# A full-height matmul behind each maxima matmul, ahead of the first attention unit

## The chip, the cores and the metric

The kernel runs on one core of one Trainium2 chip. The metric is the device time of one execution in microseconds (us). A core has five engines with queues of their own: TensorE (PE, matmuls; its weight loads are shown apart as PEld), VectorE (DVE), ScalarE (ACT), GpSimd (POOL) and SyncE (SP, which issues the DMAs here). They meet through semaphores. TensorE has a granted clock, which the profile shows as a share of full speed: 1.00 is 2.4 GHz, 0.50 is 1.2 GHz.

## The reference

The input x (4 x 1024 x 256) is layer-normalised to xn. From xn come two results: `s`, a global attention with 16 heads of 16 features over 1024 positions, and `g`, the SiLU of two layers of local attention and feed-forward over the same tokens. The output is `x + s * g`. Only the global attention is touched here:

```python
qkv = jnp.einsum('bld,ed->ble', x, w_qkv)
q, k, v = jnp.split(qkv, 3, axis=-1)          # 16 heads of 16 features, q and k turned by rope
scores = jnp.einsum('blhd,bmhd->bhlm', q, k) * scale
attn = jax.nn.softmax(scores, axis=-1)
out = jnp.einsum('bhlm,bmhd->blhd', attn, v).reshape(B, L, D)
return jnp.einsum('bld,ed->ble', out, w_out)
```

## The kernel before

The kernel has four parts that follow each other: `prepare_tokens` (normalisation, q, k and v, to about 138 us of the profile), `global_attention` (to about 852 us), the two local layers (to about 2306 us) and the final combination.

`global_attention` works through 32 units of two heads each. A unit has 1024 queries and 1024 keys per head. The softmax needs each query's largest score first, so the scores are computed twice: once as *maxima matmuls* (line 552), whose 128 x 512 results DVE reduces to one maximum per row (line 672), and once in turned form for the exponentials (line 579, with the maxima as two more rows of the operands). A head's operands lie in half of the partitions: q and k in three parts of 16 features (48 rows) and two rows of maxima (50 rows). Head j starts at partition 64 j. So a maxima matmul uses 48 of the 128 rows of the array and a score matmul 50, and two of them on different heads can run side by side.

Within a unit PE goes through 8 key tiles. Each half of a tile has two score matmuls of one head, two maxima matmuls of the other head (for the units to come, written between the scores), and then the value products of line 595: 4 matmuls of 256 columns that read all 128 rows and write 32 columns of the array each. Such a matmul of plain f32 leaves two records, so a half tile shows 8 of them. ACT turns the scores into exponentials (line 740), DVE takes the maxima. The products of a unit's last tile are done at the start of the next unit, where 16 records follow each other.

Before the first unit there is a stage of its own, which the change touches: all 32 maxima matmuls of unit 0 (`half_maxima`, twice), then the turn of its maxima (`turn_maxima`, line 571, after POOL has split them), then the first 16 maxima matmuls of unit 1. Each maxima matmul writes one of three PSUM banks and waits until DVE has taken what was there (`bank_free`). The two matrix rows of maxima go through a DMA (line 438) into the operands of unit 0, and the unit's first score matmul waits for them. The bank `ps_o`, into which the value products add, is not used until unit 0.

PE's queue is in program order; nothing reorders this stage. DVE, ACT, POOL and SP have their programs written out by hand in the same way.

Of the kernel before, what the change touches and what calls it, by code (L numbers as in the profile page):

```python
# [21 lines left out]
P = 128  # L22
# [5 lines left out]
CH = 512  # L28
# [304 lines left out]
def global_attention(nc, wt, ident_in, qs_dram, ks_dram, v_dram, stored, o_dram):  # L333

    with ExitStack() as ctx:
# [10 lines left out]
        q_st, k_st = zip(*[[sb(f"{n}_st{u}", [2 * BLOCK, L], F32R) for n in "qk"] for u in range(NB)])  # L346
# [13 lines left out]
        ps_o = ps("ps_o", [P, CH])  # L360
# [33 lines left out]
        def side(e):  # L394

            return 1 - e // 2 % 2

        def rows(j, n):
            return slice(BLOCK * j, BLOCK * j + n)

        def bank(base, use):
            return ps_m[((base if isinstance(base, int) else LEAD) + use) % M_BANKS]
# [8 lines left out]
        with nc.Block() as block:  # L411
# [130 lines left out]
            def _(pe):  # L542
                def bank_free(base, use):

                    if not isinstance(base, int) or base + use >= M_BANKS:
                        pe.wait_ge(m_used, base + use + 1 - M_BANKS)

                def maxima_scores(base, use, u, qt, j, h):

                    bank_free(base, use)  # L550
                    r = rows(j, TERMS)
                    nc.tensor.matmul(bank(base, use)[:, :], q_st[u][r, qt * P:(qt + 1) * P],  # L552
                                     k_st[u][r, h * CH:(h + 1) * CH], start=True, stop=True).then_inc(m_ready, 1)

                def operands_in(i, u):
                    if isinstance(i, int) and i == 0:
                        pe.wait_ge(k_ones, 2 * (u + 1))
                    pe.wait_ge(qk_in[u], LOADS * i + LOADS)

                def half_maxima(base, k, i, u, half):  # L560

                    if half == 0:
                        operands_in(i, u)
                    for n in range(HALF):
                        maxima_scores(base, k + n, u, 4 * half + n // 4, side(n), n % 2)

                def turn_maxima(n, base, use):

                    pe.wait_ge(split_done, n + 1)
                    bank_free(base, use)  # L570
                    nc.tensor.transpose(bank(base, use)[0:4 * TILES, 0:P], max_hl[:, :, :, :].rearrange("p a b c -> p (a b c)").bitcast(F32),
                                        ident[:, :]).then_inc(m_ready, 1)
# [83 lines left out]
                for half in range(2):  # L656
                    half_maxima(0, HALF * half, 0, 0, half)
                pe.wait_ge(ident_loaded, 16)
                turn_maxima(0, 0, 2 * HALF)
                half_maxima(0, USES, 0, 1, 0)  # L660
                body(0, True, False)
                for i in range(1, ITERS - 1):
# [1179 lines left out]
```

## Time and profile before

| | us |
|---|---|
| time, median of 3 runs | 2377.13 |
| lowest and highest of these | 2373.54, 2531.95 |
| the profiled execution: its time | 2383.68 |
| the profiled execution: span on the core | 2381.8 |
| stage ahead of unit 0, first to last maxima matmul | 152.3 to 183.7 |
| unit 0, first score matmul to the last of its products | 185.3 to 222.4 |

Mean granted TensorE clock 0.965 over the span. The table counts from the first instruction of the span. An engine's busy time says that instructions of it were under way; for PE, matmuls overlap in the array, and a matmul's time includes the time for which it waits on its own weight load. A granted clock of 0.50 doubles the time that the columns of a matmul take to pass.

### The profile page before, as it was taken

What the parts mean: (1) busy time and instruction counts of PE and PEld (TensorE: products, weight loads), DVE (VectorE), ACT (ScalarE), POOL (GpSimd) and SP (SyncE); (2) the same over time, 40 slices, a digit from 0 to 9 for tenths busy, and PEclk for the clock granted to TensorE, in tenths of its full rate; (3) what the DMA queues carried; (4) which work ended last, traced back from release to release, by engine and by line L of the source; (5) the groups of instructions that cost most, each with busy time, mean ns of one, the idle gap of its engine ahead of it and who ended that gap; (6) DMA issues with size and microseconds to landing.
All of it is one profiled execution on the core that took longest, in us unless ns stands there. A gap on an engine that the chain in (4) does not pass through costs nothing. (4 is left out here: it accounts for less than half of the span.)

```text
span 2381.8 us, 43599 instructions
## 1 busy us (share of the span) xinstructions
PE 2225.1 (93%) x14624; PEld 1298.1 (55%) x14624; DVE 1682.3 (71%) x3809; ACT 1379.1 (58%) x2538; POOL 595.1 (25%) x482
## 2 busy tenths in 40 slices
PE   7969999999999978899999999899999999999968
PEld 4533333333333346666667667567667666666534
DVE  6677999999999736666666656666657657666336
ACT  2215888888888855556456546546546556555321
POOL 4411200000000034333333334234233333323000
PEclk9966999999999998999999999999999999999989
DMA  4584222212221010000000000000100000000016
GB/s 156 179 243 128 55 64 64 64 55 64 64 59 53 19 47 1 1 1 1 0 0 0 0 0 26 1 9 1 35 1 2 0 0 0 0 0 0 1 47 180
DMA packets 71927, 96.42 MB, mean 40 GB/s; under 512 B 13884, under 2 KB 49168, under 8 KB 71696
## 3 DMA queue, kind: packets, MB, share of 16 engines
q1 hardware_dynamic: 71808, 94.78, 13.3%
q8 instruction: 81, 1.33, 0.2%
q14 instruction: 38, 0.31, 0.0%
HBM read 60.67 MB, written 39.49 MB: 42 GB/s over the span
## 5 line engine op out<-in xcount | busy, mean ns | idle before, releaser
L672 DVE TENSOR_REDUCE maxima<-ps_m 128x1 f32<-128x512 f32 x1024 | 629.5, 682 | 30.4 <-PE ps_m L552 26.5
L740 ACT ACTIVATE probs<-ps_st 128x1024 f32<-128x1024 f32 x512 | 520.8, 1024 | 171.8 <-PE ps_st L579 152.6
L552 PE MATMUL ps_m<-k_st,q_st 48*128 48x512 f32 x1024 | 398.3, 472 | 19.8 <-DMA k_st<-ks 15.9
L1278 ACT ACTIVATE l_probs<-l_probs,l_neg_max 128x256 f32<-128x256 f32 x512 | 254.1, 497 | 217.8 <-DVE l_neg_max L1414 217.8
L579 PE MATMUL ps_st<-q_st,k_st 50*128 50x512 f32 x1024 | 373.3, 450 | 1.9 <-DMA q_st<-max_rows 1.5
L595 PE MATMUL ps_o<-probs,v_st 128*32 128x256 f32 x4096 | 327.4, 398 | 0.1
L1414 DVE CUSTOM_DVE_ANT_1 l_probs<-ring,l_mask 128x256 f32<-128x256 f32 x384 | 140.1, 421 | 182.3 <-PE ring L1092 181.8
L579 PEld LDWEIGHTS ps_st<-q_st,k_st 50*128 50x128 f32 x1024 | 157.2, 189 | 198.0 <-issue 176.5
L1257 ACT COPY p_turned<-ring 128x512 f32<-128x512 f32 x256 | 139.8, 595 | 161.2 <-PE ring L1052 161.2
L1011 POOL TENSOR_SCALAR clipped<-sumsq 128x16 f32<-128x16 f32 x64 | 16.1, 252 | 765.8 <-DVE sumsq L1391 765.8
L552 PEld LDWEIGHTS ps_m<-k_st,q_st 48*128 48x128 f32 x1024 | 169.3, 193 | 52.8 <-DVE maxima L672 30.9
L1013 POOL TENSOR_TENSOR inv_norm<-clipped,halves 128x16 f32<-128x16 f32 x64 | 187.5, 2930 | 5.3
L595 PEld LDWEIGHTS ps_o<-probs,v_st 128*32 128x32 f32 x4096 | 84.8, 109 | 173.2 <-ACT probs L740 110.6
L1473 DVE SCALAR_TENSOR_TENSOR hidden<-ffn,b_l,gate 128x512 f32<-128x512 f32 x96 | 72.1, 751 | 147.2 <-PE ffn L1106 134.1
L1064 PE MATMUL l_ps_o<-p_turned,v_ring 128*64 128x128 f32 x2048 | 150.8, 285 | 25.1 <-ACT p_turned L1257 24.3
L1106 PE MATMUL ffn<-hidden,w_l 128*128 128x512 f32 x384 | 172.6, 600 | 0.0
L1426 DVE TENSOR_SCALAR l_probs<-l_probs,l_inv_total 128x256 f32<-128x256 f32 x512 | 167.6, 390 | 4.5
L1064 PEld LDWEIGHTS l_ps_o<-p_turned,v_ring 128*64 128x64 f32 x2048 | 109.4, 138 | 89.8 <-ACT p_turned L1257 43.8
L1052 PE MATMUL ring<-l_ident,l_probs 128*128 128x128 f32 x1024 | 142.8, 280 | 14.3 <-DVE l_probs L1426 14.3
L1106 PE MATMUL ffn<-f_high,w_high 128*128 128x512 f32 x352 | 148.1, 421 | 5.7 <-DVE f_low L1464 5.6
L1015 POOL TENSOR_TENSOR rope_a<-rope_a,rope_b 128x1024 f32<-128x1024 f32 x64 | 151.6, 2368 | 0.0
L1021 POOL TENSOR_TENSOR qk_n<-rope_a,inv_norm 128x1024 f32<-128x1024 f32 x64 | 124.8, 1949 | 83.0 <-PE ring L1076 72.7
(150 smaller groups left out, 3812.8 us busy)
## 6 DMA issues: line engine op xcount, KB each, us to landing
qs<-split SPq DMA_DIRECT2D x16, 512.0 KB, 3.5
ks<-split SPq DMA_DIRECT2D x16, 512.0 KB, 5.1
q_st<-qs SPq DMA_DIRECT2D x64, 128.0 KB, 2.5
k_st<-ks SPq DMA_DIRECT2D x64, 128.0 KB, 3.2
o<-o_sb SPq DMA_DIRECT2D x32, 256.0 KB, 2.4
x_in<-in_L_attn_x_dram SPq DMA_DIRECT2D x8, 512.0 KB, 5.7
v<-v_sb SPq DMA_DIRECT2D x16, 256.0 KB, 4.7
q_st<-qs SPq DMA_DIRECT2D x64, 64.0 KB, 2.9
```

What stands on the lines that cost most here:

```text
L552: nc.tensor.matmul(bank(base, use)[:, :], q_st[u][r, qt * P:(qt + 1) * P], k_st[u][r, h * CH:(h + 1) * CH], start=True, stop=True).then_in ...
L579: mm = nc.tensor.matmul(ps_st[j][:, h * CH:(h + 1) * CH], k_st[u][r, kt * P:(kt + 1) * P], q_st[u][r, h * CH:(h + 1) * CH], start=True, st ...
L595: mm = nc.tensor.matmul(ps_o[r:r + 32, q], v_st[:, kt, 2 * u + j, :], probs[:, kt % 4, j, h * CH + q.start:h * CH + q.stop], start=(kt == ...
L672: nc.vector.tensor_reduce(maxima[:, par, side(e), tile + e // 4, e % 2:e % 2 + 1], bank(base, k + e)[:, :], AX_X, ALU.max).then_inc(m_used, 1)
L740: nc.scalar.activation(probs[:, kt % 4, j, :], ps_st[j][:, :], ACT.Exp, scale=float(G_DIM) ** -0.5).then_inc(exp_done, 1)
L1013: nc.gpsimd.tensor_tensor(inv_norm[:, :], clipped[:, :], halves[:, :], ALU.pow).then_inc(inv_done, 1)
L1015: nc.gpsimd.tensor_tensor(rope_a[:, :, :], rope_a[:, :, :], rope_b[:, :, :], ALU.add).then_inc(added, 1)
L1052: mm = nc.tensor.transpose(ring[(PT + p) % 2][:, (2 * j + s) * P:(2 * j + s + 1) * P], probs[:, 2 * p + j, s * P:(s + 1) * P], wt.ident[:, :])
L1064: mm = nc.tensor.matmul(ps_o[j * HDIM:(j + 1) * HDIM, p * P:(p + 1) * P], v_ring[:, slot, head * HDIM:(head + 1) * HDIM], p_turned[:, p % ...
L1106: mm = nc.tensor.matmul(ffn[bank][:, :], a, b, start=(n == 0), stop=(n == len(operands) - 1))
L1278: nc.scalar.activation(probs[:, head, :], probs[:, head, :], ACT.Exp, bias=neg_max[:, head:head + 1], scale=-1.0, accum_out=total[:, head: ...
L1426: ins = nc.vector.tensor_scalar(probs[:, head, :], probs[:, head, :], inv_total[:, head:head + 1], None, ALU.mult)
```

## The change

One line is added in `half_maxima`. After each of the 48 maxima matmuls of the stage ahead of the first unit there is one more matmul: its stationary operand is 128 columns of `k_st[0]`, its moving operand 256 columns of `k_st[0]`, both over all 128 partitions, in the same data type as the maxima matmul, and the result goes to the first half of `ps_o`. It waits for no semaphore and sets none. Its result is never read: the first value product of unit 0 starts the bank afresh. Nothing is removed.

```diff
                     for n in range(HALF):
                         maxima_scores(base, k + n, u, 4 * half + n // 4, side(n), n % 2)
+
+
+                        nc.tensor.matmul(ps_o[:, 0:CH // 2], k_st[0][:, 0:P], k_st[0][:, 0:CH // 2], start=True, stop=True)
```

The place on PE is the start of the stage ahead of unit 0, right after the branch into `global_attention`. Names are those of the kernel; line 571 of before is line 574 now. PE before:

```order
L541 UNCONDITIONAL_BRANCH
L552 MATMUL ps_m<-k_st,q_st 128x512 x32
L571 MATMUL ps_m<-g_ident,max_hl 32x128
L552 MATMUL ps_m<-k_st,q_st 128x512 x16
L579 MATMUL ps_st<-q_st,k_st 128x512
```

And PE at the start of the same stage now:

```order
L541 UNCONDITIONAL_BRANCH
L552 MATMUL ps_m<-k_st,q_st 128x512
L568 MATMUL ps_o<-k_st 128x256
L552 MATMUL ps_m<-k_st,q_st 128x512
L568 MATMUL ps_o<-k_st 128x256
L552 MATMUL ps_m<-k_st,q_st 128x512
```

The 32 maxima matmuls in a row are now 32 pairs, and so are the 16 behind the turn; a maxima matmul's wait for its bank stands behind the added matmul of the pair before.

The second place on PE is the end of the first 32 and the turn of the maxima, as it stands now:

```order
L552 MATMUL ps_m<-k_st,q_st 128x512
L568 MATMUL ps_o<-k_st 128x256
L574 MATMUL ps_m<-g_ident,max_hl 32x128
L552 MATMUL ps_m<-k_st,q_st 128x512
L568 MATMUL ps_o<-k_st 128x256
```

One added matmul stands between the last maxima matmul of unit 0 and the turn; the queues of the other engines hold the same instructions as before.

## Rows read from the trace of the kernel before

**Rows 1.** The page, span in 40 slices of 59.5 us, tenths.
```profile
PE   7969999999999978899999999899999999999968
PEclk9966999999999998999999999999999999999989
```

**Rows 2.** Busy time by stretch; columns in the first line.
```profile
core 0: us, PE busy (x) PEld busy (x) DVE busy (x) ACT busy (x) POOL busy (x), PEclk, DMA share, GB/s
...
155.00:171.00 16.00, 16.00 (x28) 7.67 (x27) 16.00 (x28) 0.00 (x0) 1.46 (x7) 0.50 1.10 262
...
183.70:185.20 1.50, 0.03 (x1) 0.00 (x0) 0.98 (x2) 0.00 (x0) 0.00 (x0) 0.50 0.61 153
...
185.20:190.00 4.80, 4.71 (x20) 2.90 (x21) 3.91 (x7) 3.01 (x4) 0.00 (x0) 0.50 0.44 22
...
190.00:220.00 30.00, 30.00 (x170) 9.94 (x169) 18.10 (x30) 14.16 (x14) 5.35 (x4) 0.50 0.53 170
...
223.00:224.00 1.00, 1.00 (x8) 0.61 (x4) 0.76 (x2) 0.47 (x2) 0.00 (x0) 0.71 0.00 0
```

**Rows 3.** Timeline of PE ahead of unit 0: start, us, instruction, idle before and releaser.
```profile
152.30 1.19 PE L552 MATMUL ps_m<-k_st,q_st 48*128 48x512 f32 x3 [15.93 <-DMA k_st<-ks]
154.50 17.53 PE L552 MATMUL ps_m<-k_st,q_st 48*128 48x512 f32 x29 [1.01 <-DVE maxima L672]
...
174.19 1.23 PE L552 MATMUL ps_m<-k_st,q_st 48*128 48x512 f32 x3
...
185.25 0.79 PE L579 MATMUL ps_st<-q_st,k_st 50*128 50x512 f32 x1 [1.52 <-DMA q_st<-max_rows]
```

**Rows 4.** Timeline of DVE in the same stage.
```profile
153.75 19.22 DVE L672 TENSOR_REDUCE maxima<-ps_m 128x1 f32<-128x512 f32 x32
...
175.02 9.65 DVE L672 TENSOR_REDUCE maxima<-ps_m 128x1 f32<-128x512 f32 x16 [0.44 <-PE ps_m L552]
```

**Rows 5.** Groups at half clock: busy, mean ns; two ahead of unit 0, one inside.
```profile
L552 PE MATMUL ps_m<-k_st,q_st 48*128 48x512 f32 x48 | 27.9, 783 | 17.3 <-DMA k_st<-ks 15.9 <-DVE maxima L672 1.4
L552 PEld LDWEIGHTS ps_m<-k_st,q_st 48*128 48x128 f32 x48 | 13.2, 286 | 31.5 <-DVE k_st L713 16.1 <-DVE maxima L672 15.1 <-issue 0.2
...
L595 PE MATMUL ps_o<-probs,v_st 128*32 128x256 f32 x116 | 15.8, 633 | 0.0
```

**Rows 6.** Timeline of PE, units 0 and 1.
```profile
194.29 1.08 PE L595 MATMUL ps_o<-probs,v_st 128*32 128x256 f32 x8
195.30 0.79 PE L579 MATMUL ps_st<-q_st,k_st 50*128 50x512 f32 x1
195.30 0.79 PE L552 MATMUL ps_m<-k_st,q_st 48*128 48x512 f32 x1
...
207.25 1.08 PE L595 MATMUL ps_o<-probs,v_st 128*32 128x256 f32 x8
...
220.54 1.93 PE L595 MATMUL ps_o<-probs,v_st 128*32 128x256 f32 x16
...
228.09 0.64 PE L595 MATMUL ps_o<-probs,v_st 128*32 128x256 f32 x8
...
234.25 0.64 PE L595 MATMUL ps_o<-probs,v_st 128*32 128x256 f32 x8
```

**Rows 7.** Timeline of PE in a local layer: full-height matmuls at half clock.
```profile
899.37 0.63 PE L1039 MATMUL ps_q<-wqkv_high,h_low 128*128 128x512 f32 x1
899.79 0.63 PE L1039 MATMUL ps_q<-wqkv_high,h_high 128*128 128x512 f32 x1
```

**Rows 8.** Busy time by stretch around these, and around an earlier pause of PE.
```profile
900.00:902.00 2.00, 2.00 (x6) 1.52 (x6) 1.74 (x10) 1.93 (x7) 0.00 (x0) 0.50 0.00 0
...
903.00:904.00 1.00, 1.00 (x9) 0.86 (x9) 0.44 (x1) 0.53 (x2) 0.00 (x0) 1.00 0.00 0
...
75.00:76.00 1.00, 0.00 (x0) 0.00 (x0) 0.33 (x1) 0.86 (x2) 0.33 (x1) 1.00 1.05 347
...
77.00:78.00 1.00, 1.00 (x2) 0.34 (x1) 0.00 (x0) 0.00 (x0) 0.43 (x2) 0.50 0.29 97
```

## The prediction

> **What bounds the kernel now.** I read the page's slices first. PE is busy in nearly all of them, and its clock is full or nearly so except in the slices from about 120 to 240 us [rows 1]. So the place to look at is the clock around the start of the global attention. The table by stretch gives it: through the stage ahead of unit 0 PE and DVE are both busy without a break (16.00 of 16.00 us), at a clock of 0.50; unit 0 then runs at 0.50 too, for 30 us with PE busy 30.00; the clock rises at about 223.5 us [rows 2]. The reader should see that PE was never idle in those 30 us and still had half the clock.
>
> In the stage itself the timeline says who sets the pace. DVE's 32 reductions take 19.22 us with no idle time between them, 0.60 each, and the 16 behind them 9.65, again 0.60 each [rows 4]. PE's 28 matmuls after the first of the long row follow at the same 0.60, since each waits for a bank from DVE [rows 3]. A maxima matmul's 512 columns need less: two 512-column matmuls of the same data type that follow each other densely at half clock start 0.42 us apart (899.79 less 899.37) [rows 7]; I use 0.43. So PE has 0.17 us to spare per maxima matmul, while its mean record of 783 ns only shows it waiting for its weight load [rows 5]. The end of the stage is a DMA: PE is idle for 1.52 us until the rows of maxima have landed, and unit 0 starts at 185.25 [rows 3].
>
> In unit 0 PE is the bound: from one group of products to the next a half tile takes (207.25 - 194.29)/6 = 2.16 us at half clock, and in unit 1 (234.25 - 228.09)/5 = 1.23 at the full one [rows 6]. What the change could be worth stands here: 0.93 us per half tile, not in the stage that it edits.
>
> **The change: the added work.** There are 48 added matmuls. The trace has none of 256 columns in this data type over all rows. I take half of the 512-column step, 0.21 us, as its columns are half. A pair then needs 0.43 + 0.21 = 0.64 us of PE at half clock, against DVE's 0.60. DVE's cover is nearly enough and then gone: the fourth maxima matmul starts at 154.50 [rows 3], the last of the 32 starts 28 pairs later, at 154.50 + 28 x 0.64 = 172.4, its record lasts 0.78 [rows 5] and DVE's last reduction 0.60, which gives 173.8; before, DVE ended at 153.75 + 19.22 = 172.97 [rows 4]. That is +0.8 us. Behind it stand the turn of the maxima, the DMA of the rows and with it unit 0. The second 16 pairs need 16 x 0.64 = 10.2 us; started 0.8 later than 174.19 [rows 3] they end at 185.2, inside the 1.52 us that PE now waits for the DMA, which moves by at most 0.8 too. So the added work costs **+0.8 us**. The wait for a bank now stands behind an added matmul, but nothing else is queued there. No DMA and no other queue is moved.
>
> The bounds of this price: below, nothing, when the clock is full and a pair needs about half, well under DVE's 0.60. Above, nothing overlaps and a pair takes whole records, 0.783 for the maxima matmul and 0.633 for one of 256 columns [rows 5]: 1.42 us. Then the first row ends at 154.50 + 28 x 1.42 + 0.78 + 0.60 = 195.6, +22.7, and the second at 174.19 + 22.7 + 16 x 1.42 = 219.6, which is +34.4 against 185.25. I take 0.8, because the dense row of full-height matmuls [rows 7], each with a full-height weight load of its own, is the nearest to what is added, and its loads cost it nothing.
>
> On the loads there is a rule that speaks against the change. The Trainium skill (TensorE: Matmul & The Clock Gate, Part 3: Packing small matmuls) says that a weight load overlaps matmuls in flight only when its row group is another one; a full-height load shares rows with every neighbour. By that rule each pair would also pay two loads, 2 x 0.286 us [rows 5], or 1.21 us, and unit 0 would start at 154.50 + 28 x 1.21 + 1.38 - 172.97 = 16.8 us late for its maxima and about 25 us late in all. The row disagrees: full-height loads stand between full-height matmuls 0.42 us apart.
>
> **The change: the clock.** What decides is whether the new mix raises the clock, and whether that lasts. For the rise I compare what PE did. Unit 0's mix is score and maxima matmuls of two heads side by side, 50 + 48 of 128 rows at the same moment, and then full-height products, half of the time [rows 6]: 30 us of it did not raise the clock [rows 2]. The clock rose only when 16 records of products stood in a row, 220.54 to 222.4 [rows 6]. In a local layer it rose under full-height matmuls with nothing between them: 0.50 at 900 to 902, 1.00 at 903 [rows 8]. The new mix is 0.43 us of 48 rows, alone, and 0.21 us of 128. It fills less of the array than unit 0's mix, which failed. So I expect 0.50 to stay in the stage.
>
> Should it rise all the same, I expect it to be lost before it pays. At full clock DVE's 0.60 sets the pace, and PE would be idle for some 0.28 of each 0.60; then come the 1.5 us of idle PE [rows 2], and then the first two tiles of unit 0, where no products stand yet and PE waits for DVE and ACT. A pause of this kind took the clock earlier: PE idle at 75 to 76 us, and 0.50 at 77 [rows 8].
>
> So unit 0 keeps its half clock and rises where it did. **Sum:** +0.8 on the profiled execution's 2383.68 is 2384.5. The median of the runs shown is 6.55 lower, so I forecast 2377.13 + 0.8 = **2378 us**. The runs and the profiled one spread from 2373.5 to 2383.7; I take 2374 to 2385 as this case's own range.
>
> **Rivals.**
>
> *The clock rises in the stage and holds through unit 0.* For it: PE then has no idle time at all for 17 us, and the products of rows 6 show that full height counts for something. Against it: rows 2 and the pause above. It would save 14 of the 16 half tiles, from two steps ahead of 194.29 to 220.54 [rows 6], 14 x 0.93 = 13.0, and of the 16 records of 1.93 us about 0.8 (8 take 1.08 at half clock and 0.64 at full [rows 6]): 13.8. The first two tiles save nothing, as DVE sets them. 2377.1 - 13.8 = **2363 us**. The Trainium skill (TensorE: Matmul & The Clock Gate, The HAM clock gate) states the rule behind this rival: "the default state is throttled, and activity releases the throttle". By that rule, read as busy time, the time is 2363; the trace has 30 us of busy PE at 0.50 against that reading [rows 2]. Chance 0.10.
>
> *The rise at the end of unit 0 is missed.* It came once, at a short stretch that may be met or not, and the change moves that stretch by about a microsecond. Then unit 1 runs at half clock as well: 16 x 0.93 = 14.9, 2378 + 14.9 = **2393 us**, slower than before. It decides from the point where the 16 products no longer raise the clock. For it: the margin cannot be seen in one trace. Against it: the three times shown don't lie 15 us apart, except for the highest. Chance 0.18. Two or more units missed would be 2408 and up, 0.04 more.
>
> *The added matmuls don't overlap.* Between the two prices above, 25 to 34 us: **2402 to 2411 us**. For it: the maxima matmul's load waits for its bank, so it can't start early. Against it: rows 7. Chance 0.07.
>
> *The added matmul does nothing*, as it would if it hid wholly behind DVE: 2377, inside the forecast.
>
> **How the numbers follow.** The forecast has 0.58; the rival with the held clock 0.10; one unit missed 0.18; more units 0.04; no overlap 0.07; and 0.03 for something not thought of, on either side. The range reaches from the held clock, 2363 less 4 for the spread, to one missed unit, 2393 and 6 for the spread: **2359 to 2399**. That leaves out about 0.14. Two per cent of 2377, which is about what a measurement of this kernel can tell from no change, is 47.5 us; none of the priced cases reaches it. Faster by more 0.02, within 0.94, slower by more 0.04.
>
> **What the changed profile would show.** Right: in the stage the maxima matmuls of unit 0 follow each other at about 0.64 us, DVE has small gaps between reductions, the clock is 0.50 to the end of unit 0, and a half tile there takes 2.16 us. Wrong on the clock: a granted clock of 1.00 before 185 us, and half tiles of 1.23 us in unit 0 from the third tile on. Wrong on the price: maxima matmuls 1.2 us or more apart and unit 0 starting 20 us later. Wrong on the place of the rise: half tiles of 2.16 us in unit 1. What would make the whole forecast wrong is a clock that rises under a mix that fills less of the array than unit 0's does.

## The result and the profile after

The changed kernel takes **2405.4 us** (median of 4 runs, 2399.47 to 2411.14); the kernel before took 2376.44 on the same chip. The ratio is 1.013, with a 95% interval of 1.0092 to 1.0169: slower by 1.3%. One of the four runs of before took 2531.95 us in a slower state of the chip and is left out of the ratio, which is therefore not that of the two medians (1.012). The forecast was 2378 us with a range of 2359 to 2399, and about no change. It was wrong: what happened is the rival to which I had given 0.07, added matmuls that don't overlap.

The profiled execution took 2399.47 us, with a span of 2397.7. The page's slices show the same picture as [rows 1], shifted a little.

```profile
PE   7979999999999988899999999999999999999968
...
PEclk9965999999999999999999999999999999999989
```

PE is still busy in every slice, and the low clock is where it was. A busy share of nine tenths hides what has changed, since a matmul's record runs on while it waits for its weights. The timeline of PE shows it (start, us, instruction); the last line is unit 0's first score matmul.

```profile
163.96 0.79 PE L552 MATMUL ps_m<-k_st,q_st 48*128 48x512 f32 x1
164.68 0.58 PE L568 MATMUL ps_o<-k_st 128*128 128x256 f32 x1
165.19 0.79 PE L552 MATMUL ps_m<-k_st,q_st 48*128 48x512 f32 x1
165.91 0.58 PE L568 MATMUL ps_o<-k_st 128*128 128x256 f32 x1
...
216.04 0.79 PE L582 MATMUL ps_st<-q_st,k_st 50*128 50x512 f32 x1
```

A pair takes 165.19 - 163.96 = 1.23 us, not 0.64. From a maxima matmul to the added one it is 0.72 us, of which its 512 columns are 0.43; from the added one to the next maxima matmul 0.51, of which its 256 columns are 0.21. So each of the two changes leaves 0.30 us without columns. Unit 0 starts at 216.04 instead of 185.25 [rows 3], and it no longer waits for the DMA of the maxima: the queue of pairs ends last. The weight loads say where the 0.30 us lies.

```profile
163.96 0.28 PEld L552 LDWEIGHTS ps_m<-k_st,q_st 48*128 48x128 f32 x1 [0.22 <-issue]
164.68 0.29 PEld L568 LDWEIGHTS ps_o<-k_st 128*128 128x128 f32 x1 [0.44 <-issue]
165.19 0.28 PEld L552 LDWEIGHTS ps_m<-k_st,q_st 48*128 48x128 f32 x1 [0.22 <-issue]
```

Each load starts at the moment at which its own matmul's record starts, after the columns of the matmul ahead have passed; none starts beside that matmul. "Issue" means that nothing which the profile shows held it. A load and the columns behind it fill the whole distance: 0.28 + 0.43 = 0.71 of the 0.72 us, and 0.29 + 0.21 = 0.50 of the 0.51. So the 0.30 us is about one load of 128 columns that nothing covers. To the last hundredths it can't be read, since the ends of matmuls are modelled (the maxima matmul's record ends at 164.75, after the start of the load at 164.68); the distances between starts give the sum.

DVE, which set the pace before without a gap [rows 4], now waits. Its timeline and, behind it, its waits over 155 to 216 us (us in total, times, longest):

```profile
164.79 0.69 DVE L675 TENSOR_REDUCE maxima<-ps_m 128x1 f32<-128x512 f32 x1 [0.54 <-PE ps_m L552]
166.02 0.69 DVE L675 TENSOR_REDUCE maxima<-ps_m 128x1 f32<-128x512 f32 x1 [0.54 <-PE ps_m L552]
```

```profile
DVE maxima L675 <- PE ps_m L552: 24.8, 46, 0.5
```

46 waits of about 0.54 us stand where DVE had none but at the start of a row: the bound of the stage has gone from DVE to PE. The groups of the stage by shape (busy us and mean ns, idle time before) make a trap visible.

```profile
L552 PE MATMUL ps_m<-k_st,q_st 48*128 48x512 f32 x48 | 38.0, 791 | 15.9 <-DMA k_st<-ks 15.9
...
L568 PEld LDWEIGHTS ps_o<-k_st 128*128 128x128 f32 x48 | 13.8, 287 | 21.0 <-issue 21.0
```

A maxima matmul's mean is 791 ns, against 783 before [rows 5], although the distance between starts has doubled, from 0.60 to 1.23 us. The mean of a record says little about the pace; the distance between starts does.

The stretches (PE, PEld, DVE, ACT and POOL busy, then the granted clock) answer to [rows 2]: the stage and the first 20.8 us of unit 0's 30.4 at 0.50, the rise at about 237.

```profile
160.00:190.00 30.00, 30.00 (x50) 13.90 (x50) 16.98 (x25) 0.00 (x0) 1.97 (x8) 0.50 0.94 259
...
220.00:230.00 10.00, 10.00 (x60) 3.29 (x57) 6.55 (x11) 5.21 (x6) 0.00 (x0) 0.50 0.01 2
236.00:238.00 2.00, 2.00 (x20) 0.53 (x20) 1.44 (x3) 1.37 (x2) 2.00 (x1) 0.80 0.00 0
238.00:246.00 8.00, 8.00 (x81) 3.26 (x81) 7.86 (x15) 6.35 (x7) 0.35 (x1) 1.00 0.40 119
```

PE is busy for 30.00 of 30.00 us in the first of them, yet only 50 matmuls ran in it. The end of unit 0 is read from the copies of its result, one at the end of each unit (lowest, mean and highest ns, first to last start):

```profile
L733 ACT COPY o_sb<-ps_o x32: 586/588/588, 246.5 to 875.4; 128x512 f32<-128x512 f32 x32
```

With such rows every execution can be cut into the same pieces. For each kernel two traces were taken of the same program (the second is from the experiments below); all in us:

| piece | before | before, second | after | after, second |
|---|---|---|---|---|
| first maxima matmul at | 152.30 | 152.88 | 155.36 | 153.32 |
| from there to unit 0's first score matmul | 32.96 | 33.28 | **60.68** | **60.68** |
| unit 0, to its copy | 37.28 | 29.51 | 30.44 | 26.72 |
| units 1 to 31 | 629.2 | 628.9 | 628.9 | 629.0 |
| all behind that, to the end of the span | 1530.0 | 1528.1 | 1522.3 | 1524.0 |
| clock at 1.00 from | 223.6 | 204.8 | 236.8 | 226.1 |

The stage takes 60.68 us in both traces of after, and 32.96 and 33.28 in those of before: 27.7 us more by the first pair of traces, 27.4 by the second. Units 1 to 31 agree within 0.3 us; the other pieces differ by up to 7.8 us between two executions of one program. The medians are 29.0 us apart; the stage accounts for 27.7 of that, and the rest is within what the other pieces scatter.

### The profile page after: what moved, and what is told of

Read it like the earlier page. It is cut to its first block and busy times, and to the rows that moved or that the text cites. A ratio compares the mean times of both kernels' runs of the same rounds, so it can differ in the third digit from the quotient of the medians.

```text
span 2397.7 us, 43695 instructions
## 1 busy us (share of the span) xinstructions
PE 2247.2 (94%) x14672; PEld 1309.2 (55%) x14672; DVE 1686.4 (70%) x3809; ACT 1379.4 (58%) x2538; POOL 595.6 (25%) x482
## 5 line engine op out<-in xcount | busy, mean ns | idle before, releaser
L552 PE MATMUL ps_m<-k_st,q_st 48*128 48x512 f32 x1024 | 404.5, 469 | 18.5 <-DMA k_st<-ks 15.9
L1055 PE MATMUL ring<-l_ident,l_probs 128*128 128x128 f32 x1024 | 142.4, 280 | 13.4 <-DVE l_probs L1429 13.4
L511 POOL TENSOR_TENSOR max_hl<-row_max,zeros 128x16 fp32r<-128x16 f32 x32 | 7.1, 223 | 562.7 <-DVE row_max L684 562.7
```

Of the source, the lines that this page charges most:

```text
L1055: mm = nc.tensor.transpose(ring[(PT + p) % 2][:, (2 * j + s) * P:(2 * j + s + 1) * P], probs[:, 2 * p + j, s * P:(s + 1) * P], wt.ident[:, :])
```

## The experiments

The first four ask what makes the pair cost 1.23 us; A, B and C in their expectations are theories of this. **A**: PE pays about 0.30 us wherever a matmul over half the rows (48 or 50 of 128) follows one over all 128, or the reverse, because the next load then doesn't go beside the matmul ahead. **B**: loads wait wherever the two matmuls share rows, whatever their heights; this is the rule of the Trainium skill (TensorE: Matmul & The Clock Gate, Part 3: Packing small matmuls) that the prediction weighed. **C**: the columns of the added matmul are dear, 0.8 us instead of 0.21. Each of these kernels is the kernel before with another added matmul; none of the added results is read. Where a kernel ran once, its time alone decides nothing, as unit 0 differs by several us from execution to execution; the stage in its trace does.

**Same work, same rows, same height.** The added matmul reads the 48 rows that the maxima matmul ahead of it reads, and writes a score bank that is not yet in use.

```diff
                         maxima_scores(base, k + n, u, 4 * half + n // 4, side(n), n % 2)
+                        j = side(n)
+                        r = rows(j, TERMS)
+                        nc.tensor.matmul(ps_st[j][:, 0:CH // 2], k_st[0][r, 0:P], k_st[0][r, 0:CH // 2], start=True, stop=True)
```

> The added matmul reads the same 48 rows as the maxima matmul ahead of it, instead of all 128 (its result goes to a score bank that is free there). Theory A: the array pays about 0.30 us each time it goes from matmuls on half of the rows to one on all rows or back, because the next weight load then starts only after the last matmul; with equal rows nothing is paid, a pair takes about 0.64 us, unit 0 starts about 31 us after the first maxima matmul (33 before, 60.7 in the changed kernel, so 33 to 35 here) and the time is 2377 give or take the place where the clock rises. Theory B: a load is hidden only behind a matmul on other rows; rows are shared here, so a pair stays at 1.23 us, unit 0 starts 60 us after the first maxima matmul and the time is about 2405. Theory C: the columns of the added matmul are dear, 0.8 us instead of 0.21; also 1.23 us.

Measured: 2377.93 us (median of 10 runs) against 2376.98 of before, ratio 1.0013 (0.9989 to 1.0036); the stage takes 31.95 us. PE's timeline, and the loads of the same moment:

```profile
157.03 1.18 PE L552 MATMUL ps_m<-k_st,q_st 48*128 48x512 f32 x2
157.46 0.97 PE L568 MATMUL ps_st<-k_st 48*128 48x256 f32 x2
158.22 1.18 PE L552 MATMUL ps_m<-k_st,q_st 48*128 48x512 f32 x2
```

```profile
156.82 0.33 PEld L552 LDWEIGHTS ps_m<-k_st,q_st 48*128 48x128 f32 x1
157.03 0.33 PEld L568 LDWEIGHTS ps_st<-k_st 48*128 48x128 f32 x1
```

Two pairs take 1.19 us, 0.60 each: DVE's pace. The load of the added matmul starts at 157.03, together with the maxima matmul on the same rows, and its columns follow 0.43 us later, when that one's are through. So 48 more matmuls of 256 columns cost nothing, and sharing rows does not keep a load from overlapping: B is refuted. Nor does a change of output bank cost anything by itself: here it goes from `ps_m` to `ps_st` and back each time.

**Same height, the other rows.** The same with `j = 1 - side(n)`, the other head's rows.

> The added matmul reads 48 rows of the other half than the maxima matmul ahead of it. Theory A (change of row height): no change of height, the two run side by side, DVE's 0.60 us per maxima matmul sets the pace. Theory B (rows shared with the load): rows differ, so also 0.60. Theory C (dear columns): 0.8 us per pair or more.

Measured: 2379.96 us (one run), stage 32.85.

```profile
157.43 0.79 PE L552 MATMUL ps_m<-k_st,q_st 48*128 48x512 f32 x1
157.43 0.58 PE L568 MATMUL ps_st<-k_st 48*128 48x256 f32 x1
158.03 0.79 PE L552 MATMUL ps_m<-k_st,q_st 48*128 48x512 f32 x1
```

The two start at the same moment, side by side, and the pace is again 0.60. Whether rows are shared makes no difference to this pace, which DVE sets.

**Full height, a quarter of the columns.**

```diff
+                        nc.tensor.matmul(ps_o[:, 0:64], k_st[0][:, 0:P], k_st[0][:, 0:64], start=True, stop=True)
```

> The full-height matmul of the changed kernel with 64 columns instead of 256. Theories A and B (the price is that of two loads that nothing covers): 0.43 + 0.05 + 0.59 = 1.07 us a pair, unit 0 about 53 us after the first maxima matmul. Theory C (dear columns): 0.43 + 0.2 = 0.63 us a pair, 34 us.

Measured: 2394.54 us (one run), stage 53.16.

```profile
157.66 0.79 PE L552 MATMUL ps_m<-k_st,q_st 48*128 48x512 f32 x1
158.38 0.42 PE L566 MATMUL ps_o<-k_st 128*128 128x64 f32 x1
158.73 0.79 PE L552 MATMUL ps_m<-k_st,q_st 48*128 48x512 f32 x1
```

A pair takes 1.07 us. The way into the added matmul is 0.72 us as before; the way out is 0.35 instead of 0.51, shorter by the 192 columns left out (0.16 us). Three quarters of the added columns are gone, and 0.64 of the 1.23 - 0.43 = 0.80 us stay: the cost is one per change, not one per column. C falls.

**Full height, the same number, half as many changes.** Two maxima matmuls, then two added ones.

```diff
+                        if n % 2:
+                            for _ in range(2):
+                                nc.tensor.matmul(ps_o[:, 0:CH // 2], k_st[0][:, 0:P], k_st[0][:, 0:CH // 2], start=True, stop=True)
```

> As many full-height matmuls as in the changed kernel, but two after every second maxima matmul instead of one after each. Theory A (price per change of row height): half as many changes, (2 x 0.64 + 0.59)/2 = 0.94 us per maxima matmul, unit 0 about 46 us after the first maxima matmul. Theory B (price per load that shares rows): unchanged, 1.23 us and 60 us. Theory C (dear columns): 1.23 us.

Measured: 2399.16 us (one run), stage 46.40.

```profile
163.72 1.22 PE L552 MATMUL ps_m<-k_st,q_st 48*128 48x512 f32 x2
164.88 0.79 PE L568 MATMUL ps_o<-k_st 128*128 128x256 f32 x2
165.60 1.22 PE L552 MATMUL ps_m<-k_st,q_st 48*128 48x512 f32 x2
```

Two and two take 1.88 us = 2 x 0.43 + 2 x 0.21 + 2 x 0.30: 0.94 per maxima matmul. Same matmuls, same columns, same rows as the change; half the changes of height, and the loss of 27.7 us becomes 13.4. The run's time is higher than its stage says, because unit 0 took 37.3 us in this trace; the stage is what the kernel sets. A is left.

The other runs ask what the clock of unit 0 is worth and when it rises. Their letters start afresh, and each expectation says what they stand for. They add full-height matmuls *in one row*.

**Six of 512 columns at the end of unit 0's second key tile.**

```diff
+                            if first and u == 0 and kt == 1:
+                                for _ in range(6):
+                                    nc.tensor.matmul(ps_o[:, :], k_st[0][:, 0:P], k_st[0][:, 0:CH], start=True, stop=True)
                             first_half(i, n, kt, u, first)
```

> The kernel before with one thing added: six full-height matmuls of 512 columns in a row inside unit 0, at the end of its second key tile, just ahead of the first value products. Nothing in the stage ahead of unit 0. Theory A (full-height matmuls in a row raise the clock, and from here on it holds because the products have begun): the six cost 6 x 0.43 = 2.6 us, the clock goes to 1.00 within some 5 us behind them, unit 0 from its first score matmul to the copy of its output takes about 26 us (37.3 in the trace of before), and the time is 2370 to 2374. Rival (the clock rises in unit 0 at its own time, whatever is added): unit 0 stays between 26 and 40 us, the time is 2377 + 2.6 = 2380.

Measured: 2369.64 us (12 runs) against 2373.91, ratio 0.9979 (0.9967 to 0.9991). Unit 0 takes 26.6 us in the trace, with the clock at 1.00 from 193.1.

```profile
189.58 2.93 PE L652 MATMUL ps_o<-k_st 128*128 128x512 f32 x6
...
192.44 0.93 PE L595 MATMUL ps_o<-probs,v_st 128*32 128x256 f32 x8
```

That the row raised the clock is not shown by this trace alone: in the first experiment, which has no such row, it rose 10.1 us after unit 0's start (at 195.2, in the stretch below), here 8.2. But the twelve runs lie within 5.9 us, the 29 of before within 15.8.

```profile
194.00:196.00 2.00, 2.00 (x18) 0.63 (x20) 1.43 (x3) 1.05 (x2) 0.00 (x0) 0.70 1.05 343
```

The weight loads of this trace hold something that theory A lacks. The products behind the row are of full height too, but 32 columns of the array wide instead of 128, and their loads don't start beside the row's last matmul either: PEld stands still for 0.65 us, although ACT had their input ready at 190.48.

```profile
189.58 2.21 PEld L652 LDWEIGHTS ps_o<-k_st 128*128 128x128 f32 x6 [0.44 <-issue]
192.44 0.20 PEld L595 LDWEIGHTS ps_o<-probs,v_st 128*32 128x32 f32 x8 [0.65 <-issue]
```

```profile
188.54 1.94 ACT L743 ACTIVATE probs<-ps_st 128x1024 f32<-128x1024 f32 x2 [0.39 <-PE ps_st L579]
```

**Twelve at the same place** (`range(12)`).

> As before, with twelve such matmuls at the same place. Theory A: the clock rises inside the row or right behind it in every run; cost at most 12 x 0.43 = 5.1 us, less what runs at full clock; unit 0 takes 27 to 29 us; time 2372 to 2375. Rival: 2377 + 5.1 = 2382.

Measured: 2372.3 us against 2373.91, ratio 1.0 (0.9987 to 1.0012); unit 0 takes 28.6 us. The row itself costs 5.13 us, and the clock is up at 194.3, no earlier than with six.

**Twelve ahead of unit 0**, between the last maxima matmul of the stage and the first score matmul.

```diff
                 half_maxima(0, USES, 0, 1, 0)
+                for _ in range(12):
+                    nc.tensor.matmul(ps_o[:, :], k_st[0][:, 0:P], k_st[0][:, 0:CH], start=True, stop=True)
                 body(0, True, False)
```

> The kernel before with the twelve full-height matmuls ahead of unit 0, where PE waits 1.5 us for the rows of maxima: cost 5.1 - 1.5 = 3.6 us. Theory A (the prediction's point that a rise ahead of unit 0 is lost): the clock may reach 1.00 in the row, but is back at 0.50 within the first two key tiles, where PE has no products and waits for DVE and ACT; unit 0 takes 26 to 38 us as its own rise falls; time 2377 + 3.6 = 2381. Rival (a rise ahead of unit 0 holds): 1.00 from the row on, unit 0 takes 23 to 24 us, time 2377 - 13.8 + 3.6 = 2367.

Measured: 2369.86 us against 2373.91, ratio 0.9991 (0.9976 to 1.0005). The row, the first score matmul, and three stretches:

```profile
184.05 4.28 PE L662 MATMUL ps_o<-k_st 128*128 128x512 f32 x12
188.27 0.50 PE L579 MATMUL ps_st<-q_st,k_st 50*128 50x512 f32 x1
```

```profile
186.00:188.00 2.00, 2.00 (x9) 1.53 (x7) 0.00 (x0) 0.00 (x0) 0.00 (x0) 0.81 0.29 2
188.00:190.00 2.00, 1.91 (x10) 0.85 (x8) 1.19 (x2) 0.88 (x1) 0.00 (x0) 1.00 0.38 3
190.00:192.00 2.00, 1.76 (x9) 0.90 (x8) 2.00 (x5) 2.00 (x4) 0.00 (x0) 1.00 0.40 30
```

The clock rose inside the row and stayed up through the first two tiles, in which PE has pauses. Unit 0 took 22.9 us, the shortest here (the last of these experiments has the same). My step that such a rise would be lost again is refuted for this execution. At 2366.44 us it was among the fastest of the ten (2366.35 to 2376.36), so whether the rise held in all of them is not shown.

**Eight there and four at the end of the second tile.**

> The kernel before with eight full-height matmuls of 512 columns in a row ahead of unit 0, where PE waits for the rows of maxima, and four more at the end of unit 0's second key tile. If the clock is raised by the first row and kept or raised again by the second, unit 0 takes 23 to 26 us in nearly every run; cost at most 8 x 0.43 - 1.5 + 4 x 0.43 = 3.6 us, less at full clock; time 2366 to 2369, about 0.3% under before. If the first row is too short for a rise, unit 0 takes what it took with six at the end of the second tile, 26.6 us, and the time is 2371.

Measured: 2370.18 us (12 runs) against 2376.18, ratio 0.9978 (0.9962 to 0.9993). In its trace the clock did not rise behind the eight, 183.85 to 187.63, and it rose behind the four, 192.28 to 194.35. Between them and after, at first, it is 0.50:

```profile
194.00:196.00 2.00, 2.00 (x13) 0.70 (x12) 0.00 (x0) 0.00 (x0) 0.00 (x0) 0.50 1.12 360
```

At 196.5 it was up, and unit 0 took 26.4 us. This version and the one with six are the only ones whose interval of the ratio lies below 1, by 0.2%, some 4 to 6 us.

**The change's own 48 matmuls, all in one row ahead of unit 0.** The line of the change, word for word, in a loop of 48 at the place of the twelve.

> The same 48 full-height matmuls of 256 columns as in the changed kernel, but all in one row behind the last maxima matmul of the stage, ahead of unit 0. Theory A (the price was that of 96 changes of row height): two changes are left, the row takes at most 48 x 0.21 = 10.2 us at half clock and rather 7 since the clock rises in it, less the 1.5 us that PE waits anyway; the stage from the first maxima matmul to unit 0 is 38 to 42 us (60.7 in the changed kernel) and unit 0 takes 23 us at full clock; time 2368 to 2374, 30 us under the changed kernel. Theory B (each full-height load is exposed): 48 x (0.21 + 0.30) = 24 us, stage 55 us, time 2388 or more.

Measured: 2371.79 us against 2376.18, ratio 1.0 (0.9979 to 1.0021).

```profile
185.44 7.61 PE L662 MATMUL ps_o<-k_st 128*128 128x256 f32 x48
192.97 0.50 PE L579 MATMUL ps_st<-q_st,k_st 50*128 50x512 f32 x1
```

```profile
188.00:190.00 2.00, 2.00 (x14) 2.00 (x14) 0.00 (x0) 0.00 (x0) 0.00 (x0) 0.72 0.38 3
190.00:192.00 2.00, 2.00 (x19) 2.00 (x18) 0.00 (x0) 0.00 (x0) 0.00 (x0) 1.00 0.27 2
```

The same 48 matmuls that cost 27.7 us between the maxima matmuls take 7.61 us together. They lengthen the stage by 6.2 us (39.13 against 32.96), the clock rises within the row, and unit 0 takes 22.9 us, which gives the time back. So the work as such is not what the change costs; its place between the maxima matmuls is.

**Before and after once more**, unchanged, for a second trace of each.

> The kernel before once more, for a second trace. Theory A (the place of the clock's rise in unit 0 differs from execution to execution of one kernel): unit 0 takes another time than 37.3 us, anything from 26 to 40, with the parts behind it within 10 us of the first trace. Rival (the rise belongs to the 16 products at the unit's end): 37 us again.

> The changed kernel once more, for a second trace. The stage ahead of unit 0 is expected at 60.7 us again to within 0.5, with 1.23 us from one maxima matmul to the next; unit 0 at any length from 26 to 38 us, since the place where its clock rises is its own from execution to execution; time 2395 to 2412.

Measured: 2374.58 and 2395.53 us, one run each; the pieces stand in the table above. In the second trace of before the clock is up at about 205 (before: 223.6), within unit 0:

```profile
200.00:204.00 4.00, 4.00 (x28) 1.36 (x24) 2.35 (x5) 1.73 (x3) 0.97 (x3) 0.50 1.02 367
204.00:206.00 2.00, 2.00 (x20) 0.49 (x16) 1.42 (x3) 1.36 (x2) 1.92 (x2) 0.80 0.12 31
206.00:208.00 2.00, 2.00 (x21) 0.88 (x17) 2.00 (x5) 1.66 (x2) 2.00 (x1) 1.00 0.00 0
```

## Why the prediction was wrong

**The step that failed is the price of a pair**, 0.43 + 0.21 = 0.64 us, and with it "+0.8 us". It rested on [rows 7], a dense row of full-height matmuls whose loads cost nothing, "the nearest to what is added". Those rows are near in the added matmul and far in its neighbour: there, full height follows full height. The change puts half height next to full height 48 times, and each change costs 0.30 us on either side. With the measured 1.23 us my own formula gives 154.50 + 28 x 1.23 + 1.38 - 172.97 = 17.4 us for the first row, and the rest of the loss comes from the second, as the rival said. The rival's lower price, 25 us, was 2.7 short, 1.5 of it because I let the first three matmuls start as before: they took 154.50 - 152.30 = 2.20 us to the fourth [rows 3], three pairs take 3.69.

**The trace of before showed such a change, and I read past it.** A half tile of unit 0 takes 2.16 us at half clock [rows 6], and its columns are 2 x 0.43 for the score and maxima matmuls, which run side by side, and 1.93 - 1.08 = 0.85 for 8 records of products (16 in a row against 8 [rows 6]), 1.71 us in all. The other 0.45 us lies at the two changes of height: 1.15 us from the score matmul at 195.30 to the products at 196.45, less 2 x 0.43, is 0.29; and 1.01 from the products at 194.29 to 195.30 [rows 6], less 0.85, is 0.16. The first is a load of 128 columns, the second one of the products' 32. In the trace of before, PE around one of them, behind the score matmul at 195.30 [rows 6], and then PEld:

```profile
195.89 0.62 PE L579 MATMUL ps_st<-q_st,k_st 50*128 50x512 f32 x1
...
196.45 1.08 PE L595 MATMUL ps_o<-probs,v_st 128*32 128x256 f32 x8
```

```profile
195.30 0.29 PEld L579 LDWEIGHTS ps_st<-q_st,k_st 50*128 50x128 f32 x1 [0.81 <-issue]
...
195.47 0.33 PEld L579 LDWEIGHTS ps_st<-q_st,k_st 50*128 50x128 f32 x1
...
196.45 0.20 PEld L595 LDWEIGHTS ps_o<-probs,v_st 128*32 128x32 f32 x8 [0.65 <-issue]
```

The second score matmul's load starts at 195.47, beside the first one, of the same height. The loads at 195.30 and 196.45, after a change, start only with their own matmul, and PEld stood still 0.81 and 0.65 us before, with "issue" as the only cause. In a pair of the change both loads are 128 columns wide. Priced from this, two changes are 0.58 us, a pair 1.22, and unit 0 starts 154.50 + 28 x 1.22 + 1.38 - 172.97 = 17.1 and then 174.19 + 17.1 + 16 x 1.22 - 185.25 = 25.6 us late: 2403 us, against the 2405.4 that came.

**The rule of the Trainium skill gave the right number for another reason.** The Trainium skill (TensorE: Matmul & The Clock Gate, Part 3: Packing small matmuls) has a load overlap only matmuls of another row group; by it I had worked out 1.21 us a pair, and 1.23 were measured. But matmuls on the very same 48 rows overlapped their loads, and those of [rows 7] on the same 128. What matters in these runs is whether the shape of the weights changes, in rows (up to 64, or 128) or in columns. Over the whole trace of before, 12998 of the 13109 loads behind a matmul of the same shape start more than 0.09 us ahead of the end of that matmul's record. Of the 1504 loads behind one of another shape none does (0.073 us at most), neither of the 228 where only the rows change nor of the 304 where only the columns do. So theory A holds, but height is one case of it. I was right that the rows contradicted the rule, and wrong to take that for proof that the pair was cheap.

**Right:** the clock stayed at 0.50 through the stage under the new mix (30.00 us busy at 0.50); no DMA and no other queue added to the time (at the turn of the maxima PE waited 1.1 us, 1.9 before); the units behind unit 0 take what they took (629 us).

**Wrong, without effect on the result:** that a clock raised ahead of unit 0 is lost again, refuted for the traces of two kernels (twelve and 48 in a row); there the rival's saving was well priced, 37.28 - 22.90 = 14.4 us against 13.8. And that the rise comes with the 16 products at the end of unit 0: it came 38 us after unit 0's start in one trace of before and 19 us after it in the other. So the rival "the rise is missed" (0.18) hung on a place that is not fixed.

**Still open:** why the rise comes where it does. Unit 0 took 30.4 and 26.7 us after the change against 37.3 and 29.5 before; two traces of each don't show whether the change helped there.

## What to carry to other kernels

Count how often PE goes between matmuls over half the rows and matmuls over all of them, or between weights of different width, and price each such change by the spacing of starts in a place that has one with a load as wide; a matmul that is cheap in a row of its kind need not be cheap between others. When work of both heights must be done, put each height in a row where the data allow it: the same 48 matmuls cost 27.7 us in between, and in one row the time stayed within 0.2% of before, the earlier rise of the clock included. A row that is proof of a price must agree with the new place in its neighbours as well as in its shape.

## What the runs showed of the hardware

- A change between 48-row and 128-row matmuls of this data type cost 0.30 us at a granted clock of 0.50 in either direction, about the 0.28 to 0.29 us of a 128-column load, and did not depend on the columns that pass (out of the added matmul 0.51 us with 256 columns and 0.35 with 64, which differ by the 192 columns themselves).
- Loads overlapped the matmul ahead on the same rows when the height was the same: 0.60 us for 512 + 256 columns, set by DVE. In the trace of before no load out of 1504 did so where rows or columns of the weights changed.
- The clock's rise in unit 0 moved between executions of one program (18.7 and 38.3 us after the unit's start), which is 7.8 us of the time. In the eight traces without a row of four or more added full-height matmuls it rose 10.1 to 38.3 us after the unit's start, in the five with one no later than 9.3. In these five the clock rose in such a row or within some 2 us behind one, of four (2.07 us) to 48 (7.61 us); behind the row of eight ahead of unit 0 (3.78 us) it did not. Each kernel with a row has one trace, so this is a count and not a rule.
